# Trailing the sums of read-back messages behind the messages themselves, and loads four groups ahead

## The edit

On TensorE the sums of group h - 1 are made in the iteration that made those of h before. On VectorE the additions of group h - 2 are made where those of h - 1 stood. The broadcast loads `wide` and `high` get four buffers with four semaphores, and wait for the group four earlier in place of two. The tile numbers of the additions come into VectorE's registers with one load for four groups, in place of one for each. The source tile numbers are kept as bf16 in place of f32.

```diff
--- before.py
+++ after.py
@@ -847,7 +847,7 @@
     with ExitStack() as ctx:
         c = Core(nc, ctx)
         RING = 4
-        wide = c.sb("m_wide", [P, 2, W * P], BF16)
+        wide = c.sb("m_wide", [P, RING, W * P], BF16)
         member = c.sb("m_member", [P, 2, W, P])
         BOTH = TILES + LOWS
         hot = c.sb("m_hot", [P, 2, W, BOTH], BF16)
@@ -855,7 +855,7 @@
         spot = c.sb("m_spot", [P, W])
         place = c.sb("m_place", [P, RING, W], I32)
         rows = c.sb("m_rows", [P, RING, W, WIDE])
-        high = c.sb("m_high", [STACK, 2, W * P], BF16)
+        high = c.sb("m_high", [STACK, RING, W * P], BF16)
         pick = c.sb("m_pick", [STACK, 2, W * P], BF16)
         back = c.sb("m_back", [P, RING, PG, 2 * WIDE])
         match = c.sb("m_match", [P, 2, 2 * PG, P])
@@ -866,7 +866,7 @@
         ps_sum = c.ps("m_ps_sum", [P, 2, 512])
         total = ps_sum[:, :, 0:PG * D].rearrange("p s (q d) -> p s q d", q=PG)
         chunks = back[:].rearrange("p r q (j d) -> p r (q j) d", j=2)
-        wide_in = [c.sem("m_wide_in0"), c.sem("m_wide_in1")]
+        wide_in = [c.sem(f"m_wide_in{r}") for r in range(RING)]
         members, hots, picks, ranked, read, spots, places, types, masked, summed, rowed, counted = (
             c.sem("m_" + s) for s in ("members", "hots", "picks", "ranked", "read", "spots", "places", "types", "masked",
                                       "summed", "rowed", "counted"))
@@ -900,11 +900,11 @@
         @block.sync
         def _(sp):
             def bring(i, r):
-                g, s = RING * i + r, r % 2
-                wait(sp, members, g - 1)
-                wait(sp, picks, g - 1)
-                sp.dma_start(wide[:, s], group(dsts, g).partition_broadcast(P)).then_inc(wide_in[s], 16)
-                sp.dma_start(high[:, s], group(highs, g).partition_broadcast(STACK)).then_inc(wide_in[s], 16)
+                g = RING * i + r
+                wait(sp, members, g - RING + 1)
+                wait(sp, picks, g - RING + 1)
+                sp.dma_start(wide[:, r], group(dsts, g).partition_broadcast(P)).then_inc(wide_in[r], 16)
+                sp.dma_start(high[:, r], group(highs, g).partition_broadcast(STACK)).then_inc(wide_in[r], 16)
 
             def fetch(i, r):
                 h = RING * i + r
@@ -960,17 +960,18 @@
 
         @block.vector
         def _(dve):
-            def matrices(g, s, i):
+            def matrices(g, r, i):
+                s = r % 2
                 wait(dve, summed, g - 1)
-                dve.wait_ge(wide_in[s], 32 * (i + 1))
-                dve.tensor_scalar(member[:, s].rearrange("p w e -> p (w e)"), wide[:, s], k.iota_p[:, 0:1], None,
+                dve.wait_ge(wide_in[r], 32 * (i + 1))
+                dve.tensor_scalar(member[:, s].rearrange("p w e -> p (w e)"), wide[:, r], k.iota_p[:, 0:1], None,
                                   ALU.is_equal).then_inc(members, 1)
                 dve.tensor_tensor(hot[:, s, :, 0:TILES], bc(k.iota[:, 0:TILES].unsqueeze(1), [P, W, TILES]),
                                   bc(k.src_tile[:, items(g)].unsqueeze(2), [P, W, TILES]), ALU.is_equal).then_inc(hots, 1)
                 dve.tensor_tensor(hot[:, s, :, TILES:], bc(k.iota[:, 0:LOWS].unsqueeze(1), [P, W, LOWS]),
                                   bc(k.cols[:, 0, items(g)].unsqueeze(2), [P, W, LOWS]), ALU.is_equal).then_inc(hots, 1)
                 wait(dve, ranked, g - 1)
-                dve.tensor_scalar(pick[:, s], high[:, s], k.type_row[:, 0:1], None, ALU.is_equal).then_inc(picks, 1)
+                dve.tensor_scalar(pick[:, s], high[:, r], k.type_row[:, 0:1], None, ALU.is_equal).then_inc(picks, 1)
 
             def results(g, r, i):
                 s = r % 2
@@ -1001,8 +1002,10 @@
                 dve.tensor_tensor(match[:, r % 2, 0:MINE], bc(chunks[:, r, 0:MINE, D].unsqueeze(2), [P, MINE, P]),
                                   bc(k.iota[:].unsqueeze(1), [P, MINE, P]), ALU.is_equal).then_inc(extras, 1)
 
-            def add(h, s):
-                tiles = load_numbers(nc, mybir.EngineType.DVE, tile_of[:, pairs(h)], TILES - 1)
+            def homes(h, n):
+                return load_numbers(nc, mybir.EngineType.DVE, tile_of[:, bass.ds(h * PG, n * PG)], TILES - 1)
+
+            def add(h, s, tiles):
                 dve.wait_ge(totals, PG * (h + 1))
                 for q in range(PG):
                     wait(dve, added, PG * h + q)
@@ -1010,14 +1013,17 @@
                     dve.tensor_tensor(mine, mine, total[:, s, q], ALU.add).then_inc(added, 1)
 
             def step(i, n, sums):
+                top = RING * (i - LAG)
+                if sums:
+                    skip = 2 if isinstance(top, int) and top == 0 else 0
+                    tiles = homes(top - 2 + skip, RING - skip)
                 for r in range(RING):
                     g = RING * i + r
-                    matrices(g, r % 2, RING // 2 * i + r // 2)
-                    h = RING * (i - LAG) + r
+                    matrices(g, r, i)
                     if sums:
                         choose(i - LAG, r)
-                    if sums and not (isinstance(h, int) and h == 0):
-                        add(h - 1, (r - 1) % 2)
+                        if r >= skip:
+                            add(top + r - 2, r % 2, tiles[PG * (r - skip):])
                     if not (isinstance(g, int) and g == 0):
                         results(g - 1, (r - 1) % RING, i if r else i - 1)
                     move_on(g, r % 2, n)
@@ -1036,10 +1042,13 @@
             dve.wait_ge(types, GS)
             dve.scalar_tensor_tensor(k.z_type[:], k.skip, LOW / FAR, k.z_type[:], ALU.mult, ALU.add).then_inc(masked, 1)
             with dve.Fori(LATE, SUMS) as i:
+                tiles = homes(RING * i - 2, RING)
                 for r in range(RING):
                     choose(i, r)
-                    add(RING * i + r - 1, (r - 1) % 2)
-            add(RING * SUMS - 1, 1)
+                    add(RING * i + r - 2, r % 2, tiles[PG * r:])
+            tiles = homes(RING * SUMS - 2, 2)
+            add(RING * SUMS - 2, 0, tiles)
+            add(RING * SUMS - 1, 1, tiles[PG:])
 
         @block.tensor
         def _(pe):
@@ -1075,8 +1084,7 @@
                 for t in range(W):
                     pe.matmul(both[:, s, t, TILES:], pick[:, s, t * P:(t + 1) * P], k.type_table[:], start=True, stop=True)
 
-            def sum_up(i, r):
-                h = RING * i + r
+            def sum_up(h, r):
                 pe.wait_ge(matches, h + 1)
                 pe.wait_ge(extras, h + 1)
                 wait(pe, added, PG * (h - 1))
@@ -1093,8 +1101,9 @@
                     product(g, r % 2)
                     kinds(g, r % 2)
                     before(g, r % 2)
-                    if sums:
-                        sum_up(i - LAG, r)
+                    h = RING * (i - LAG) + r
+                    if sums and not (isinstance(h, int) and h == 0):
+                        sum_up(h - 1, (r - 1) % RING)
 
             for n in range(PARTS):
                 step(PER * n, n, n >= 2)
@@ -1104,7 +1113,8 @@
                     step(i, n, n >= 1)
             with pe.Fori(LATE, SUMS) as i:
                 for r in range(RING):
-                    sum_up(i, r)
+                    sum_up(RING * i + r - 1, (r - 1) % RING)
+            sum_up(RING * SUMS - 1, RING - 1)
 
         @block.scalar
         def _(act):
@@ -1930,7 +1940,7 @@
                         stage_sort(nc, k)
                     stage_edges(nc, k, x)
                 stage_weights1(nc, k, w)
-                k.src_tile = q.sb("src_tiles", [P, ITEMS])
+                k.src_tile = q.sb("src_tiles", [P, ITEMS], BF16)
                 k.src_low = q.sb("src_lows", [P, ITEMS], BF16)
                 k.skip = k.cols[:, 1]
                 stage_buckets(nc, k)
```

## The program it belongs to

```python
h = jnp.maximum(_layernorm(x, axis=-1), 0.0)
row, col = src, dst
x_col = h[col]
alpha = jax.nn.sigmoid(x_col @ Wa_w + Wa_b)
neigh = x_col * alpha
aggr = jax.ops.segment_sum(neigh, row, num_segments=x.shape[0])
out = jnp.tanh(h @ Wn_w + Wn_b + (aggr @ Wg_w + Wg_b))
x = x + out
```

## Where the time went without the edit

| | |
|---|---|
| time, median of 3 runs | 5409.19 us (5407.59 to 5412.15) |
| the profiled execution, its own time | 5430.26 us |
| its span in the profile | 5428.5 us |
| indirect stores of message_rows (GpSimd) | 348 to 2642 us of the span |
| first read-back, last read-back | 906.8 us, 2907.8 us |

### Its profile

The page is one execution under the profiler, slowest core; times in us unless marked ns, Lnnn a source line. Parts: engine busy times, 40 slices in busy tenths (PEclk is TensorE's granted clock), DMA queues, the critical chain, the costliest instruction groups (busy, mean ns, idle before and its releaser), DMA issues. The chain is left out here.

```text
span 5428.5 us, 118933 instructions
## 1 busy us (share of the span) xinstructions
PE 3745.2 (69%) x23756; PEld 2779.1 (51%) x23757; DVE 3453.1 (64%) x10166; ACT 2635.8 (49%) x6674; POOL 3379.9 (62%) x3384
## 2 busy tenths in 40 slices
PE   1366676777777777777665457777777777777774
PEld 1254454666665666666555434444444444444442
DVE  3665556778777777777655665555555555555555
ACT  0111111334333333443564257677777777777774
POOL 2037777677777777777300077777777777777771
PEclk8587878999999999999998755555555555555555
DMA  3565534786687767776555533333333333333334
GB/s 108 124 144 131 116 89 124 182 190 163 161 191 186 170 160 159 160 159 157 148 155 137 128 82 76 76 80 74 74 79 74 74 78 74 77 74 74 79 73 108
DMA packets 585091, 646.65 MB, mean 119 GB/s; under 512 B 109233, under 2 KB 518642, under 8 KB 584632
## 3 DMA queue, kind: packets, MB, share of 16 engines
q1 hardware_dynamic: 413279, 396.10, 31.3%
q0 software_dynamic: 107328, 215.37, 15.5%
q10 hardware_dynamic: 64153, 32.28, 2.4%
HBM read 459.60 MB, written 196.53 MB: 121 GB/s over the span
## 5 line engine op out<-in xcount | busy, mean ns | idle before, releaser
L1154 POOL DMA_INDIRECT message_rows<-m_rows,m_place x1664 | 1727.3, 1038 | 597.9 <-issue 509.7
L1561 POOL DMA_INDIRECT g_rows<-h_rows,g_place x1664 | 1610.8, 968 | 586.6 <-issue 424.1
L1730 PE MATMUL g_ps<-g_rows,g_member 128*128 128x129 f32 x3328 | 1204.8, 494 | 446.4 <-DVE acc L1662 240.9
L1730 PEld LDWEIGHTS g_ps<-g_rows,g_member 128*128 128x128 f32 x3328 | 830.8, 311 | 744.5 <-issue 360.1
L1085 PE MATMUL m_ps_sum<-m_back,m_match 128*128 128x128 f32 x4992 | 685.8, 288 | 463.9 <-ACT m_match L1126 458.4
L1115 ACT COPY m_rows<-m_ps_rows 128x512 f32<-128x512 f32 x416 | 243.6, 585 | 1539.4 <-PE m_ps_rows L1068 956.9
L1085 PEld LDWEIGHTS m_ps_sum<-m_back,m_match 128*128 128x128 f32 x4992 | 607.8, 196 | 528.4 <-issue 377.6
L1800 ACT ACTIVATE g_member<-g_away,g_weight,g_minus 128x128 f32<-128x128 f32 x1664 | 820.1, 493 | 61.0 <-PE g_ps L1730 0.4
L1662 DVE SCALAR_TENSOR_TENSOR acc<-acc,g_shrink,g_ps 128x129 f32 x1664 | 577.6, 347 | 395.9 <-DVE acc L1662 208.8
L1795 ACT ACTIVATE g_away<-iota,dst_cols 128x128 f32<-128x128 f32 x1664 | 644.9, 388 | 0.0
L1010 DVE TENSOR_TENSOR sum_rows<-sum_rows,m_ps_sum 128x128 f32 x1248 | 358.7, 287 | 352.8 <-PE m_ps_sum L1085 206.0
(11 more groups left out here) (275 smaller groups left out, 4796.7 us busy)
## 6 DMA issues: line engine op xcount, KB each, us to landing
m_back<-message_rows SPq DMA_DIRECT2D x1248, 129.0 KB
m_wide<-item_dst SPq DMA_DIRECT2D x416, 128.0 KB
g_wide<-item_dst SPq DMA_DIRECT2D x104, 512.0 KB
message_rows<-zero SPq DMA_DIRECT2D x392, 129.0 KB, 4.8
m_high<-item_high SPq DMA_DIRECT2D x416, 87.0 KB
message_rows<-m_rows,m_place POOLq DMA_INDIRECT x1664
g_rows<-h_rows,g_place POOLq DMA_INDIRECT x1664
pre_rows<-sum_rows ACTq DMA_DIRECT2D x14, 448.0 KB, 6.5
```

The source lines that it names most:

```text
L1154: pool.indirect_dma_start(k.table_d[:], bass.IndirectOffsetOnAxis(place[:, r, t:t + 1], 0), rows[:, r, t, :], None, bounds_check=SPOTS - 1 ...
L1561: pool.indirect_dma_start(rows[:, r, j, 1:D + 2], None, k.h1_d[:], bass.IndirectOffsetOnAxis(place[:, r, j:j + 1], 0)).then_inc(row_in[r], 16)
L1730: pe.matmul(ps[:, j % BANKS, 0:D + 1], member[:, j % SLOTS], rows[:, r, j, 0:D + 1], start=True, stop=True).then_inc(summed, 1)
```

## Measured

The kernel now needs 2.2% more time.

| | us | ratio to before (95% interval) |
|---|---|---|
| before, median of 4 runs | 5408.99 (5407.59 to 5412.15) | |
| after, median of 4 runs | 5526.92 (5522.32 to 5530.82) | 1.0217 (1.0199 to 1.0235) |
| after, the profiled execution; its span | 5530.82; 5529.0 | |
| indirect stores of message_rows | from 343.9 us until after 2748.5 us (start of the last) | |
| first and last read-back issued | 895.8 us, 3041.3 us | |

What follows compares the result with a forecast made beforehand. GpSimd's indirect stores were taken to set the pace while stores and sums run together; about 50 of 66 us of real waits would go, nothing elsewhere: 5409 - 50 = 5359 us, range 5320 to 5406 us.

Steps and rivals of the forecast that it cites:

- one register load for four groups shortens VectorE's sequence: VectorE's additions of sums: one load in place of four shortens its work, where about 0.62 us stood before an addition.
- the 0.62 us of idle before one addition: VectorE, before an addition of sums: idle of about 0.62 us that fewer register loads would shorten.
- slack by their busy sums: Stage with stores and sums: TensorE and VectorE, busy 4.2 and 4.3 us per 5.6 us group, both then have slack.
- GpSimd's stores were the limit of the stage: Scatter stage, 907 to 2641 us: GpSimd's indirect stores set the pace, busy 1296.6 us and idle 437.8 us.
- about 66 us of their idle were real waits: GpSimd's idle before stores, 907 to 2641 us: 372 us can't be touched, about 66 us are real waits.
- where 50 had been taken: Stage with stores and sums: the change gains about 50 of the 66 us; the starts of four parts keep the rest.
- TensorE's waits for the match matrices: TensorE's 252.4 us of waits for ScalarE's match matrices shorten, as one group of trail gives these a whole iteration.
- The loop with sums alone was said to gain nothing: After 2641 us, only sums left: ScalarE waits for read-back DMAs, which the trail doesn't hasten; no gain.
- The compare with bf16 source tiles: The compare reading source tiles: bf16 was expected to leave it at its element rate.
- The way to a slower kernel that had been named: Read-back buffers asked for later, VectorE stalls on m_back: 0.15 us for each of 310 groups, 5455 us; chance of slower 0.12.

## Looking back

### Why the prediction was wrong

**What decided the outcome.** One part of the change costs more than all the others gain together. With the register load alone put back to one for each group, the kernel took 5325.46 us: 83 us faster than before (5408 us), where the full change was 118 us slower (5526.92 us). So the single load of 12 tile numbers for four groups, at the head of each iteration, costs 201 us. On the kernel before, the same load alone cost 186 us (5594.19 us). The other parts (the trails of one group, the four buffers, the bf16 numbers) were not run one by one; only their sum is known.

**The step that failed** was "one register load for four groups shortens VectorE's sequence". It took the number of loads for their price, and a price that hardly counted. Register time goes by the number of values: 3 took 0.756 us, 6 took 1.381 us, 12 took 2.867 us, about 0.23 us for each, so four groups in one load save 0.16 us of 3.02. No row that the forecast stands on shows a load; the trace of the kernel before has them at 0.756 us for 3 numbers, which raises the question of what 12 take. The forecast read the 0.62 us of idle before one addition as what there was to save. But that place was not typical: from 1200 to 2400 us, 217 groups, such idle stood before the additions of the kernel before only 20 times, 11.6 us in all, and mostly VectorE waited there for TensorE's sums (101.8 us), so that the load cost nothing more.

```profile
DVE sum_rows L1010 <- issue: 11.6, 20, 0.7
```

The Trainium skill, in "DMA: Bandwidth & Descriptors", section "Latency and other measured facts", gives a `tensor_load` a floor of about 600 ns, which the compiler amortizes by unrolling four times. Read as advice to put several loads into one, this would have pointed the wrong way. No run here shows such a saving for pair_row: doubling the numbers added 0.63 us and doubling them again 1.49 us. The Trainium skill, in "Runtime: NRT & Kernel Launch", section "Instruction fetch mechanics", gives about 200 ns per register even for bulk loads. Under "The launch sequence" the same page of the Trainium skill says that such loads fetch registers from HBM. The loads here read a tile in SBUF, and the 0.23 us per number of pair_row is near that figure.

**What the loads cost depends on what stands around them, not on their sum.** One short load for each group, behind the match compare, shows as about 0.32 us of idle before the additions (72.3 us in some 224 groups), and VectorE has nearly that much slack: with no load at all, the additions going to fixed rows, the kernel took 5314.52 us, only 11 us less. The very same loads in a row at the head of the iteration took it to 5605.21 us. There only one 0.26 us addition goes right before, and VectorE stands still for the whole stretch: 4.0 us with four loads in a row, 3.45 us with one load of 12, twice 1.45 us with two loads of 6. The times fall in that order: 5605, 5527, 5440 us, and 5325 us where the loads are spread singly. Moved behind the first match, the load of 12 gave 5532.02 us: VectorE then stood still about 2.15 us before the additions and waited 127.0 us for sums before its match compares (91.1 us with the load at the head), and the sum of it came out the same.

**Why a stall once in four groups isn't absorbed.** VectorE and TensorE had been given slack by their busy sums: about 4.3 and 4.2 us in a group of 5.6 us. But each of the two waits for the other within one iteration: the counting matmuls need m_hot, VectorE's 0/1 matrices, of the same group, and VectorE may run ahead only as far as two PSUM buffers and two match buffers let it. In the kernel after, TensorE waited 201.5 us for m_hot between 1200 and 2400 us, 3.6 us in the iteration shown, and GpSimd, which stores the messages and sets the pace, waited 97.4 us for their places m_place (43.5 us before) and 48.2 us for their rows m_rows (0.9 us before). That the buffers of two are what keeps the slack from taking up 3.4 us at once is argued from the program; no run gave them more.

**The clock fell too, and its share is open.** TensorE's granted clock from 907 to 2641 us was 0.87, against 0.97 before. Around one gap of 3.62 us it read 1.00 ahead, and 0.50 for the next 2.9 us, which is 1.2 in place of 2.4 GHz; eight matmuls of m_ps_rows took 2.07 us there and 1.15 us ahead of the gap. But the length of the stalls accounts for most of the loss without it. An estimate: from 1200 to 2400 us the load of 12 left VectorE 3.45 us of bare "issue" time in each iteration, one short load for each group 1.58 us (72.3 us before additions and 16.3 us at the heads, in 56 iterations), and 77 iterations that write messages hold a load. The difference times 77 is 144 us; from the first store to the last the changed kernel took 176 us more than with short loads (2404.6 against 2229.0 us). Loads of 6 took 101 us more, and the estimate gives 101; four short loads in a row took 240 us more, and it gives 186. What is left over, 32 and 54 us, stays open between the clock and the waits that a stall brings with it. The times of the kernels don't follow the clock alone: from 1200 to 2400 us it was 0.92 in the kernel before with the long load (5594 us) and 0.89 with four loads in a row (5605 us), both slower than the changed kernel with 0.87. No run changed the clock alone.

**What was right.** That GpSimd's stores were the limit of the stage, and that about 66 us of their idle were real waits, fits what the rest of the change gained. With short loads the last store began at 2573.3 us in place of 2641.2 us; about 4 of these 68 us were won before the first store, so 64 us within the stage, where 50 had been taken. From 1200 to 2400 us it stored 895 times (868 before), with 16.5 us of waits for m_place (43.5 before), and TensorE's waits for the match matrices fell from 252.4 to 77.8 us. The loop with sums alone was said to gain nothing: from the last store to the last read-back it took 267 us with short loads and 267 us before, and 293 us with the load of 12, whose stall stands there too. The compare with bf16 source tiles kept its 558 ns. The rest of the 83 us was not traced to a cause. Behind the last read-back the profiled execution of the kernel before took 2521 us and the one with short loads 2487 us, but the kernel before with the long load, whose code there is the same, took 2489 us, so the 34 us are no gain of the change that these runs show.

**The way to a slower kernel that had been named,** read-backs asked for later so that VectorE stalls on m_back, did not occur: with both trails in place and short loads, the match compares waited 0.8 us for m_back between 1200 and 2400 us, 9.3 us before the change. The kernel did turn out slower, but by another cause, which had no chance of its own in the forecast.

### What to carry to other kernels

Before fusing register loads, read how long each takes for its number of values; where the time goes by the value, as here, one load for four groups saves next to nothing. Look also at how often the load leaves its engine idle at all before pricing what a fusion saves: one place of a timeline is no mean. What counted here was the unbroken stretch in which an engine's sequencer did only register work: short loads, one in each group behind a 0.55 us compare, hid more than half of their length, while a stretch of 1.4 us or more behind a 0.26 us addition hid nothing. And slack that was read as an average over a group did not take up a delay gathered into one place.

### What the runs showed of the hardware that was not expected

- A load's price per number differs by tile: VectorE's loads of 16 numbers from tile_row took 1.10 us, 0.07 us each, while 12 from pair_row took 2.87 us, 0.24 us each. TensorE's loads of 4 numbers from tile_row took 0.33 us, 0.08 us each. Both tiles lie in one partition and hold int32; no run tells why. Kernel after, view of the line that holds the loads:

```profile
L110 PEldq TENSOR_LOAD <-tile_row x416: 327/333/621, 336.4 to 2732.3; - x139
...
L110 DVEq TENSOR_LOAD <-pair_row x105: 831/2867/3209, 896.0 to 3047.9; - x105
L110 DVEq TENSOR_LOAD <-tile_row x104: 1096/1104/1125, 3310.3 to 5458.9; - x104
```

- 416 short register loads, 315 us in all, on an engine that is busy four fifths of the stage (968.96 of 1200 us) cost about 11 us of the kernel's time; the same 416 in rows of four cost 291 us.
- Behind a TensorE gap of 3.62 us the granted clock was 0.50 for the next 2.9 us, though the engine was busy 2.53 us of them.
